# Cross-attention and routed feed-forward block: row transfers in two parts, expert weights loaded and halved later

**Profile.** One profiled execution on the slowest core, in us unless ns is written; L12 is line 12 of the kernel. 1 busy time (PEld: TensorE's weight loads), 2 busy tenths in 40 slices (PEclk: granted clock), 3 DMA queues, 4 the chain that ended last, 5 costly groups with the idle time before them and its releaser, 6 DMA issues.

```text
span 215.4 us, 3372 instructions
## 1 busy us (share of the span) xinstructions
PE 149.9 (70%) x1264; PEld 112.6 (52%) x1264; DVE 143.8 (67%) x360; ACT 94.6 (44%) x129; POOL 42.9 (20%) x41
## 2 busy tenths in 40 slices
PE   0174000638589756996477799999999999999920
PEld 0041000506478745995375477667666676667610
DVE  0368606527989999899949758876996666555620
ACT  2034401398289997696334522247224322232200
POOL 1000000013996847688200000000000000000000
PEclk9999555555559796699555899999999999999985
DMA  4685375730249700030000120000000100000001
GB/s 128 231 241 156 65 180 156 151 113 0 72 106 200 207 2 0 6 99 0 5 0 0 52 49 0 3 0 2 0 3 0 30 22 0 2 0 3 2 11 38
DMA packets 7521, 12.55 MB, mean 58 GB/s; under 512 B 3856, under 2 KB 5648, under 8 KB 6832
## 3 DMA queue, kind: packets, MB, share of 16 engines
q1 hardware_dynamic: 7504, 12.33, 21.4%
HBM read 9.71 MB, written 2.62 MB: 57 GB/s over the span
## 4 chain that ended last, share of the span: by engine, by line
PE 49%; DVE 20%; DMA 20%; issue 4%; SPq 2%; ACT 1%; ACTq 0%
PE ps L970 14%; PE ps L947 7%; PE ps L946 7%; PE ps L945 7%; DMA x_sb<-x 7%; DMA QS<-qd 6%; DVE wl L606 4%; PE ps L868 4%; DMA qd<-QT 4%; DVE mx L570 4%; DMA kd<-KT 3%; PE ps L958 3%; PE ps L884 2%; PE ps L854 2%; DVE Sm L571 2%
## 5 line engine op out<-in xcount | busy, mean ns | idle before, releaser
L485 ACT ACTIVATE egu<-ps,winv 128x512 f32<-128x512 f32 x34 | 23.4, 687 | 51.2 <-PE ps L947 51.1
L970 PEld LDWEIGHTS ps<-eds,egu 128*128 128x128 f32 x272 | 35.4, 192 | 6.2 <-DVE egu L795 1.6
L787 DVE SCALAR_TENSOR_TENSOR egu<-ps,winv,egu 128x512 f32<-128x512 f32 x34 | 25.4, 749 | 19.2 <-ACT egu L485 19.1
L970 PE MATMUL ps<-eds,egu 128*128 128x128 f32 x272 | 36.3, 276 | 0.5 <-DVE egu L795 0.5
L946 PE MATMUL ps<-xl,wh 128*128 128x512 f16 x68 | 26.3, 387 | 0.0
L947 PE MATMUL ps<-xh,wl 128*128 128x512 f16 x68 | 26.3, 387 | 0.0
L945 PE MATMUL ps<-xh,wh 128*128 128x512 f16 x68 | 26.2, 386 | 0.0
L356 POOL TENSOR_TENSOR Pl<-KS,Ph 128x616 f16<-128x616 f32 x16 | 22.0, 1376 | 14.0 <-ACT KS L400 13.3
L795 DVE TENSOR_TENSOR egu<-egu,ps 128x512 f32<-128x512 f32 x32 | 21.9, 685 | 1.1 <-PE ps L958 0.3
L399 ACT ACTIVATE Ph<-Sm,bias 128x616 f16<-128x616 f32 x16 | 12.9, 809 | 11.0 <-DVE Sm L571 11.0
L833 PE MATMUL ps<-cf,VR 64*77 64x64 f32 x16 | 2.3, 336 | 21.0 <-ACT VR L452 21.0
(11 more groups left out here) (116 smaller groups left out, 248.9 us busy)
## 6 DMA issues: line engine op xcount, KB each, us to landing
QS<-qd SPq DMA_DIRECT2D x2, 1152.0 KB
KS<-kd SPq DMA_DIRECT2D x6, 231.0 KB
egu<-eg SPq DMA_DIRECT2D x1, 1088.0 KB, 16.3
egu<-eu SPq DMA_DIRECT2D x1, 1088.0 KB, 15.6
eds<-ed SPq DMA_DIRECT2D x1, 1088.0 KB, 12.0
qd<-QT SPq DMA_DIRECT2D x2, 384.0 KB, 5.6
x_sb<-x SPq DMA_DIRECT2D x2, 256.0 KB
od<-QT SPq DMA_DIRECT2D x2, 256.0 KB, 2.0
```

The costliest lines, as they stand in the source:

```text
L485: nc.scalar.activation(sg[:, n % 2], ps[:, n % 2, :], ACT.Silu, scale=winv[:, 0:1]).then_inc(silu_ready, 1)
L787: i = nc.vector.scalar_tensor_tensor(out=up_dst[:, m % 2], in0=ps[:, 2 + m % 2, :], scalar=winv[:, 1:2], in1=sg[:, m % 2], op0=ALU.mult, o ...
L970: last = mm(ps[:, 6, P * r:P * (r + 1)], hw[:, n % 2, P * r:P * (r + 1)], eds[:, u], start=(at == 0 and r == 0), stop=(at == UNITS - 1 and ...
```

**Timings so far.**

| what | value |
|---|---|
| time, median of 3 executions | 217.19 us (217.0 to 219.29) |
| span of the profiled execution | 215.4 us |
| its mean granted TensorE clock | 0.818 of full speed |
| busy: PE, DVE, ACT, POOL | 149.9, 143.8, 94.6, 42.9 us |
| first scores matmul | 48.63 us |
| first turn of the attention loop (L868) | 56.74 us |
| first expert-stage down product after the routing weights (L970) | 123.69 us |
| `egu<-eg`: issued at 3.49 us, from issue to landing | 16.3 us |
| `egu<-eu`: issued at 7.03 us, from issue to landing | 15.6 us |
| `out<-xn` (two, one a half) | 256 KB each |

**Computes.**

```python
def attn(x, y, wq, wk, wv, wproj):          # 16 heads of 8, mask: key > query
    q, k, v = heads(x @ wq.T), heads(y @ wk.T), heads(y @ wv.T)
    scores = einsum('bhqd,bhkd->bhqk', q, k) / sqrt(8)
    a = softmax(where(triu(ones(s, s_kv), k=1), -inf, scores))
    return merge(einsum('bhqk,bhkd->bhqd', a, v)) @ wproj.T
def ffn(h):                                  # all 32 experts are computed
    w = top-8-of-32 gate with groups (sigmoid, top 2 of 4 groups), times 2.5
    g, u = einsum('th,eih->eti', h, expert_gate), einsum('th,eih->eti', h, expert_up)
    o = einsum('eti,ehi->eth', silu(g) * u, expert_down)
    return sum over the 8 chosen of w * o  +  shared_mlp(h)
x = x + attn(layernorm(x), ctx, ...)
x = x + ffn(layernorm(x))
```

**Modification.** Each half of `x` is loaded in two transfers of 64 partitions instead of one whose outermost dimension is 2, and each half of the output is stored in two, the second from ScalarE's queue. `ctx` and the attention weights are loaded from ScalarE's queue. The loads of `egu` move from the start of the queue to behind the spread of the first half's queries. Their magnitudes move from ScalarE's early stage into steps 0 and 1 of the attention loop, the reduction across partitions into step 3 of GpSimd's loop, the scale factors into step 3 of VectorE's; ScalarE makes all four slices of `wh` in steps 4 to 7 (before: two ahead of the loop, two in steps 1 and 2) and orders the last two key batches in steps 2 and 3 (before: 4 and 5); VectorE makes its four slices of `wl` in steps 6 to 9 (before: 3 to 6), GpSimd its four in steps 8 to 15 (before: 6 to 13).

```diff
--- before.py
+++ after.py
@@ -235,13 +235,17 @@
             v = t.rearrange("(f n) s d -> f (n s) d", f=HALVES)[hf]
             return v.rearrange("(a h l) d -> h a (l d)", h=2, l=RL)
 
-
-
-        WN, W_EARLY, W0 = 4, 2, 1
-
-        WLN, WLV, WLOW0, WLOW1 = 8, 4, 3, 6
+        def rows_of(t, hf, h):
+
+            return t[P // 2 * h:P // 2 * (h + 1), hf].rearrange("p l d -> p (l d)")
+
+
+
+        WN, W0 = 4, 4
+
+        WLN, WLV, WLOW0, WLOW1 = 8, 4, 6, 8
         LOW_ACT = 3
-        KEYS_ACT = (4, 5)
+        KEYS_ACT = (2, 3)
 
 
 
@@ -256,15 +260,12 @@
         @block.sync
         def _(sp):
             def load_rows(hf):
-                sp.dma_start(x_sb[:, hf].rearrange("p l d -> p (l d)"), token_view(x, hf)).then_inc(s_x[hf], 16)
+                for h in range(2):
+                    sp.dma_start(rows_of(x_sb, hf, h), token_view(x, hf)[h]).then_inc(s_x[hf], 16)
 
             load_rows(0)
-            sp.dma_start(ctx_sb[:, :, :], ctxT).then_inc(s_ctx, 16)
-            sp.dma_start(wat[:, :, :], wattn).then_inc(s_ctx, 16)
             sp.dma_start(cf[:, :], cf32).then_inc(s_cf, 16)
             load_rows(1)
-            sp.dma_start(egu[:, 0], eg).then_inc(s_eg, 16)
-            sp.dma_start(egu[:, 1], eu).then_inc(s_eu, 16)
             sp.dma_start(cb[:, :], cbf16).then_inc(s_cb, 16)
             sp.dma_start(ch[:, :], cf16).then_inc(s_cb, 16)
 
@@ -296,6 +297,8 @@
             sp.dma_start(VS, vd.rearrange("b e c n -> (b e) c n")).then_inc(v_spread, 16)
             spread_keys(1)
             spread_queries(0)
+            sp.dma_start(egu[:, 0], eg).then_inc(s_eg, 16)
+            sp.dma_start(egu[:, 1], eu).then_inc(s_eu, 16)
             store_queries(1)
             spread_queries(1)
             sp.dma_start(gw[:, :], gwT).then_inc(s_gw, 16)
@@ -311,8 +314,8 @@
                 sp.dma_start(CT[:, hf], od[hf].rearrange("c r e n -> e c r n")).then_inc(c_spread[hf], 16)
             for hf in range(HALVES):
                 sp.wait_ge(y_ready, hf + 1)
-                sp.dma_start(token_view(out, hf), y[:, hf].rearrange("p l d -> p (l d)")).then_inc(s_out, 16)
-            sp.wait_ge(s_out, 16 * HALVES)
+                sp.dma_start(token_view(out, hf)[0], rows_of(y, hf, 0)).then_inc(s_out, 16)
+            sp.wait_ge(s_out, 32 * HALVES)
 
         def value_part(bank, k):
 
@@ -334,9 +337,6 @@
             pool.wait_ge(consts_set, 1)
             nc.gpsimd.memset(VV[:, :, VC - 1:VC], 1.0).then_inc(consts_set, 1)
 
-            pool.wait_ge(wmax_ready, 2)
-            nc.gpsimd.partition_all_reduce(wall[:, :], wmax[:, :], P, bass.bass_isa.ReduceOp.max).then_inc(wall_ready, 1)
-            pool.wait_ge(wall_ready, 1)
             for bank in range(2):
 
                 pool.wait_ge(v_rest, bank + 1)
@@ -347,6 +347,10 @@
                 pool.wait_ge(v_split, bank + 1)
             pool.wait_ge(k_spread[1], 16 * PARTS)
             for t in range(NT):
+                if t == 3:
+                    pool.wait_ge(wmax_ready, 2)
+                    nc.gpsimd.partition_all_reduce(wall[:, :], wmax[:, :], P, bass.bass_isa.ReduceOp.max).then_inc(wall_ready, 1)
+                    pool.wait_ge(wall_ready, 1)
 
                 pool.wait_ge(exps_ready, t + 1)
                 if t:
@@ -426,6 +430,8 @@
                     act.wait_ge(w3T_psum, hf + 1)
                     nc.scalar.copy(W3T[:, hf], ps[0:3 * NE, MISC, 0:TOK // 2].bitcast(BF16)).then_inc(w3T_ready, 1)
 
+            act.dma_start(ctx_sb[:, :, :], ctxT).then_inc(s_ctx, 16)
+            act.dma_start(wat[:, :, :], wattn).then_inc(s_ctx, 16)
             act.wait_ge(k_psum, 1)
             nc.scalar.copy(KT[:, :, 0], ps[:, 2:4, 0:KV]).then_inc(k_high, 1)
             act.wait_ge(k_rest, 1)
@@ -438,6 +444,10 @@
                     act.wait_ge(wmax_ready, 1)
                 nc.scalar.activation(wabs, wgu[:, k], ACT.Abs, accum_out=wmax[:, k:k + 1]).then_inc(wmax_ready, 1)
 
+            def store_rows(hf):
+                act.wait_ge(y_ready, hf + 1)
+                act.dma_start(token_view(out, hf)[1], rows_of(y, hf, 1)).then_inc(s_out, 16)
+
             def rows_turned(hf):
                 act.wait_ge(xnT_psum, hf + 1)
                 nc.scalar.copy(xnT[:, hf], ps[:, 3 * hf, :]).then_inc(xnT_ready, 1)
@@ -445,17 +455,11 @@
             rows_turned(0)
             act.wait_ge(v_psum, 1)
             nc.scalar.copy(VT[:, :].rearrange("p (f n) -> p f n", f=HALVES), ps[:, 4:6, 0:KV]).then_inc(v_copied, 1)
-            magnitudes(0, s_eg)
-            magnitudes(1, s_eu)
-
             act.wait_ge(v_spread, 16)
             nc.scalar.copy(VR[:, :].rearrange("p (r c) -> p r c", c=C), VS.rearrange("p c r -> p r c")).then_inc(v_ordered, 1)
             rows_turned(1)
             act.wait_ge(k_spread[0], 16 * PARTS)
             key_order([2, 3])
-            act.wait_ge(wfac_ready, 1)
-            for f in range(W_EARLY):
-                weights_high(f)
             act.wait_ge(consts_set, 1)
             exps(0)
             exps(1)
@@ -473,8 +477,14 @@
                 if t in KEYS_ACT:
                     act.wait_ge(k_spread[1], 16 * PARTS)
                     key_order([6 + KEYS_ACT.index(t)])
-                if 0 <= t - W0 < WN - W_EARLY:
-                    weights_high(W_EARLY + t - W0)
+                if t == 0:
+                    magnitudes(0, s_eg)
+                if t == 1:
+                    magnitudes(1, s_eu)
+                if 0 <= t - W0 < WN:
+                    if t == W0:
+                        act.wait_ge(wfac_ready, 1)
+                    weights_high(t - W0)
                 post(0, t)
             for hf in range(HALVES):
                 for u in range(UNITS):
@@ -487,6 +497,9 @@
                         post(0, NT)
                     if hf == 0 and u:
                         post(1, u - 1)
+                    if hf and u == 1:
+                        store_rows(0)
+            store_rows(1)
 
         @block.vector
         def _(v):
@@ -727,7 +740,7 @@
                     stages = [s for s in stages if next(s, NT) != NT]
 
             def rows_norm(hf):
-                v.wait_ge(s_x[hf], 16)
+                v.wait_ge(s_x[hf], 32)
                 if hf:
                     v.wait_ge(xn_ready, hf)
                 yield from row_stats([x_sb[:, hf, r] for r in range(RL)])
@@ -745,7 +758,6 @@
             beside(keys_split(), norm)
             beside(queries_split(0), norm)
             all_of(norm)
-            weight_factors()
             v.wait_ge(k_spread[0], 16 * PARTS)
             key_order([0, 1])
             together(values_high(0), values_high(1))
@@ -763,6 +775,8 @@
                 if t + 3 < NT:
                     beside(shift(t + 3), stage, n)
                 now[0] = t - 0.25
+                if t == 3:
+                    weight_factors()
                 if t < LOW_ACT:
                     evacuate_low(t, v, nc.vector.tensor_copy)
                 if 0 <= t - WLOW0 < WLV:
```

**Forecast.** It took the DMA-bound set-up, the loop's first half with VectorE and ScalarE full, and the bare end store as what matters: 217.2 - 5.5 (end) - 8.5 (set-up) + 9 (loop) = 212.2 us, predicted 212, between 206 and 217.5.

**Outcome.** Slower: a run takes 2.6% more time than it did.

The changed kernel takes 223.09 us (221.89 to 224.51, four executions) against 217.26 us, a ratio of 1.0264 with a 95% interval of 1.0201 to 1.0327: slower. Its profiled execution has a span of 221.8 us and a time of 223.59 us. The mean granted clock of its four executions was 0.923, 0.790, 0.797 and 0.803, at 223.59, 222.59, 224.51 and 221.89 us, so the clock doesn't order them.

The account below looks back on a forecast made before the run.

Parts of the forecast that it names:

- the sum for the loop: First half of the attention loop: moved magnitudes and high halves on ScalarE, later low halves on VectorE, 9 us lost.
- The end gives 5.5 us: After the last add: output store spread from about two DMA engines to 16, saving about 5.5 us.
- The set-up gives 8.5 us: Up to the first scores: key store starts about 5.5 us earlier and takes about 3 us less, 8.5 us saved.
- the spread would be unchanged: Set-up: the query spread stays at 13.4 us, since the expert load queues behind it.
- The strongest way to be slower: Steps 0 to 9 serialise ScalarE and VectorE (14 us), set-up saves only 4: 221.7 us; slower by over 1% given 0.12.

**Why the prediction was wrong.**

The forecast was 212 us, faster; the kernel took 223.09 us, slower than 217.26.

**The main cause is the reduction across partitions that the change puts into step 3 of GpSimd's loop.** It takes 0.37 us itself, but GpSimd did nothing for 9.22 us ahead of it and 7.12 us behind it; the first 3.9 us of that it would have waited for the magnitudes anyway, as the kernel with a copy in its place did for 4.01 us. The low part of the probabilities comes from GpSimd in every step, so TensorE waited 12.7 us for it and ScalarE 10.5 us for TensorE. With a plain copy in the reduction's place, all else as changed, the kernel took 211.59 us instead of 223.09, and the way from the first scores to the last add was 10.2 us shorter. With a spare reduction put into the same step of the kernel before, it took 231.67 us instead of 217.39, with pauses of 9.54 and 7.07 us. The Trainium skill, GPSIMD Engine Reference, section 2.1 Instruction dispatch, says that the first call to a freshly loaded GpSimd kernel pays a code load of about 6 us that no instruction in the profile shows. The traces agree that a wait stands there without a row of its own, but they have two, of 9.2 to 9.5 us ahead of the operation and 7.1 to 7.6 us behind it, and the spare reduction, the second of its program, had both again. What fills the pauses isn't seen here.

The step that failed is the sum for the loop: 9 us lost, which priced what the change moves on ScalarE and VectorE and gave the moved reduction nothing, while the way from the first scores to the end of the last add grew by 15.57 us, 10.2 of them by the reduction. The trace of before had a sign of it: behind the reduction the first `TENSOR_TENSOR` of GpSimd stood idle for 7.45 us with the releaser "issue", though nothing that it needed was late. It was ahead of the loop, and no piece of GpSimd lay on the chain that ended last; the pause ahead of the reduction couldn't be read there, as GpSimd was idle for 23.3 us anyway.

Point by point:

- *The end gives 5.5 us.* Right: the time after the last add went from 8.39 to 3.06 us, 5.33 less. The reading that each output store ran on two of 16 engines holds too: from 208 to 213 us, with only the store running, the DMA share of the kernel before was 0.12, two sixteenths. Share times stretch times 16 was 13.5 engine-microseconds before (0.09, 9.4 us) and 14.9 after (0.30, 3.1 us), about the same work on more engines. The Trainium skill, DMA: Bandwidth & Descriptors, section Why a DMA increments its semaphore by 16 and not by 1, says that a transfer uses the largest number of engines, at most 16, that divides the slowest dimension of both its access patterns; a dimension of 2 then gives two, and these numbers agree.
- *The set-up gives 8.5 us.* Too much: the first scores came 3.84 us earlier. The key store did start 4.1 us earlier (5.5 forecast) and took 2.8 us instead of 6.7 (3 less forecast), so its landing came 8.1 us earlier, nearly as said. That it had been slow by the expert weights beside it fits: with the rows split and the weights still at the start it took 7.05 us. But behind it the query store began 7.5 us earlier only, released by VectorE's query split, and took 8.53 us instead of 7.89. So 1.2 us were lost up to the query spread, which began 6.9 us earlier and took 16.41 us instead of 13.37. The forecast that the spread would be unchanged failed in that execution; with the reduction alone taken out it took 13.62 us and the scores started at 42.15, 6.5 us earlier. Holding the weights back until the spread had landed made it 12.87, so their loading beside it is worth about 0.75 us by one execution of each; why one execution had 16.41 stays open.
- *The loop loses 9 us by the moved work.* The mechanism was right and its size too large: without the reduction the way from the first scores to the end of the last add was 5.4 us longer than before (6.2 up to the first add of the attention output). Steps 6 to 9, forecast at about 4.3 us each, came 3.7 to 3.9 us apart there. The new order of the halves and key orders alone, on the kernel with the row transfers, made 3.9 us of it: ScalarE is full for 18 of 18 us in the middle of the loop with either order, but VectorE's low halves no longer lie beside that. That leaves 1.5 us for the magnitudes and the rest (2.6 by the loop alone), less than the 4.4 us of ScalarE that the magnitudes take, but not clear of the 1 to 3 us by which executions of one kernel differ.
- Those errors of the set-up and of the moved work were of opposite sign, which is why the kernel without the reduction came out at 211.59 us, close to 212. That agreement isn't a proof of the terms.
- *The strongest way to be slower*, full serialisation of ScalarE and VectorE plus a slowed query spread at 221.7 us, had nearly the time but the wrong cause: between 67.5 and 78.5 us, where the loop stood still, ScalarE was busy for 0.50 us and VectorE for 0.74.

What the loads were worth: with the row transfers in two parts alone, and all else as before, the kernel took 204.99 us, 5.7% under the kernel before. Deferring the expert weights, the larger part of the change, shows no gain, though no run has it alone: with the rows split and the weights still at the start, the first scores came at 43.29 us in one profiled kernel and at 41.24 us in another; with the weights deferred they came at 44.79 us, and at 42.15 us with the reduction left out. The loads of `ctx` and the attention weights from ScalarE's queue weren't run alone either; in the changed kernel, which has them, the row loads took a median of 4.9 us and the key store began at 14.26 us, against 3.2 and 11.86 with the row transfers alone, so they may have cost some of the set-up. What the deferral led to, the work made inside the loop, cost 5.4 us there and 10.2 us for the reduction.

**What to carry to other kernels.**

Ahead of moving a GpSimd operation of another kind than its neighbours into a loop, look in the trace for idle time with no releaser around it where it stands now: here 0.37 us of reduction cost 10 to 14 us in the loop, while in the kernel before, ahead of the loop, no piece of GpSimd lay on the chain that ended last. A transfer whose outermost dimension is 2 is worth splitting wherever it is waited for: two small edits gave 12.4 us, partly because transfers issued behind them landed sooner too. And when work is moved between steps of a loop, compare which engines are full in the same step; two full engines side by side are cheaper than one after the other.

**What was not expected of the hardware.**

- The pause ahead of the reduction has about the same length counted from the end of GpSimd's last operation, and not from the arrival of its data: 9.22 us where the magnitudes came 5.35 us ahead of it, and 9.54 us where they had been there for almost 40 us when that operation ended. In the kernel before, where GpSimd had been idle for 23.3 us, the reduction ran 0.13 us behind the last magnitude.
- In the kernel before a `CAST` ran behind the reduction without a pause of that kind, at 43.70 us, released by VectorE, and the `TENSOR_TENSOR` behind it stood for 7.45 us. With the reduction gone from ahead of the loop that pause was gone too: in the changed kernel the same pair was 0.27 us apart.
- The row transfers held up transfers of another shape: with them split, the gate weights landed 7.7 us after issue instead of 16.3.
